# Quantising five query tiles on GpSimd, with x moved ahead in the stream, in a cross-attention and FFN kernel

## The diff under test

Eight x units come first in the stream. Sixteen row sums (before: twelve) go to VectorE, by one `tensor_tensor_reduce` that adds the two halves of a tile and sums the result. The own x tiles 0 to 4 are rounded by GpSimd in three passes (`quantise`), from offsets that ScalarE writes into another buffer (`offset_pool`); VectorE keeps tiles 5 to 7, behind the context tiles. GpSimd's normalisation and mask additions become steps of its list, and all lists have new orders. (The new lists of ScalarE and TensorE are left out here.)

```diff
--- before.py
+++ after.py
@@ -43,64 +43,69 @@
 FP8_MAX = 448.0
 ULP_AT = 2.0 ** 20
 FLOOR = 1.5 * 2.0 ** 14
+CEIL = 2.0 ** 30
 
 X_UNITS = C_UNITS = OWN_U + REST_U
 
-STREAM = list('xcxxx' + 'cxxx' * 4 + 'c' * 11)
+STREAM = list('xxxxxxxxcxxxcxxxcxxccccccccccccc')
 assert STREAM.count('x') == X_UNITS and STREAM.count('c') == C_UNITS
 ORDER = [(w, STREAM[:i].count(w)) for i, w in enumerate(STREAM)]
 REST = [(w, u) for w, u in ORDER if u >= OWN_U]
 
-SUM_VECTOR = [2 * u + 1 for u in range(X_UNITS) if u % 4 != 3]
+SUM_VECTOR = [2 * u + 1 for u in range(X_UNITS)]
 SUM_SCALAR = [c for c in range(NT) if c not in SUM_VECTOR]
 LN_GROUPS = [[0], [1, 2], [3, 4], [5, 6], [7]]
 
 
-QSEQ = ([('x', t) for t in range(3)] + [('c', k) for k in range(KT)] + [('x', t) for t in range(3, TB)])
+X_POOL = [0, 1, 2, 3, 4]
+X_VECTOR = [t for t in range(TB) if t not in X_POOL]
+X_AHEAD = 0
+QSEQ = ([('x', t) for t in X_VECTOR[:X_AHEAD]] + [('c', k) for k in range(KT)]
+        + [('x', t) for t in X_VECTOR[X_AHEAD:]])
 PIECES = [[(0, 3), (3, 3), (6, 2)], [(0, 2), (2, 4), (6, 2)]]
 NP = len(PIECES[0])
 PE_F = PIECES[0][0][1]
 
 
 SCALAR_ORDER = """
...
 """
 VECTOR_ORDER = """
-    sum.1 top.0 sum.3 cabs.0 top.1 sum.5 top.2 top.3 top.4 top.5 cabs.1 top.6 cabs.2 own.0 sum.9
-    cabs.3 top.7 top.8 sum.11 sum.13 top.9 top.10 cabs.4 cabs.5 top.11 top.12 top.13 sum.17 top.14
-    sum.19 top.15 top.16 top.17 top.18 cabs.6 top.19 sum.21 cabs.7 top.20 top.21 sum.25 top.22 top.23
-    cabs.8 top.24 top.25 sum.27 cabs.9 sum.29 top.26 top.27 top.28 top.29 cabs.10 cabs.11 top.30
-    top.31 cabs.12 xtop.0 cabs.13 xmax.0 cabs.14 cabs.15 cabs.16 cabs.17 cabs.18 cabs.19 cabs.20
-    xscale.0 cabs.21 cabs.22 cabs.23 cabs.24 cabs.25 round.x0 cabs.26 cabs.27 less.x0 cabs.28 cabs.29
-    cabs.30 cabs.31 ctop.0 round.x1 cscale.0 less.x1 round.x2 round.c0 less.x2 alpha.0 less.c0
-    round.c1 round.c2 less.c1 round.c3 less.c2 fours.3 round.c4 less.c3 fours.4 less.c4 round.c5
-    round.c6 round.c7 less.c5 twos.3 fours.5 fours.6 less.c6 less.c7 round.x3 round.x4 fours.7 add.0
-    twos.4 add.1 inverse.0 less.x3 twos.5 less.x4 add.2 round.x5 twos.6 twos.7 less.x5 add.3 inverse.1
-    ftop.0 low.0 round.x6 add.4 less.x6 fscale.0 low.1 flow.00 flow.01 flow.02 add.5 inverse.2 low.2
-    result.00 result.01 round.x7 low.3 result.02 less.x7 add.6 low.4 inverse.3 add.7 result.03 ftop.1
-    low.5 result.04 inverse.4 fscale.1 low.6 flow.10 result.05 low.7 flow.11 result.06 flow.12
-    result.07 result.10 result.11 result.12 result.13 result.14 result.15 result.16 result.17
+    sum.1 sum.3 top.0 top.1 top.2 sum.5 top.3 sum.7 top.4 top.5 sum.9 sum.11 top.6 top.7 top.8 top.9
+    top.10 sum.13 cabs.0 top.11 sum.15 top.12 sum.17 cabs.1 own.0 sum.19 top.13 top.14 sum.21 top.15
+    top.16 top.17 cabs.2 cabs.3 sum.23 top.18 top.19 top.20 sum.25 top.21 top.22 top.23 sum.27 top.24
+    top.25 sum.29 top.26 top.27 top.28 sum.31 top.29 top.30 top.31 xtop.0 xmax.0 xscale.0 cabs.4
+    cabs.5 cabs.6 cabs.7 cabs.8 cabs.9 cabs.10 cabs.11 cabs.12 cabs.13 cabs.14 cabs.15 cabs.16 cabs.17
+    cabs.18 cabs.19 cabs.20 cabs.21 cabs.22 cabs.23 cabs.24 cabs.25 cabs.26 cabs.27 cabs.28 cabs.29
+    cabs.30 cabs.31 ctop.0 cscale.0 alpha.0 round.c0 less.c0 round.c1 less.c1 round.c2 less.c2
+    round.c3 round.c4 less.c3 less.c4 round.c5 fours.3 round.c6 less.c5 round.c7 less.c6 less.c7
+    fours.4 twos.3 add.0 add.1 twos.4 inverse.0 fours.5 round.x5 add.2 add.3 less.x5 twos.5 low.0
+    fours.6 inverse.1 fours.7 round.x6 twos.6 twos.7 low.1 less.x6 add.4 round.x7 ftop.0 less.x7 add.5
+    inverse.2 fscale.0 low.2 flow.00 flow.01 flow.02 low.3 result.00 add.6 add.7 result.01 low.4
+    inverse.3 ftop.1 result.02 result.03 fscale.1 low.5 inverse.4 result.04 flow.10 flow.11 low.6
+    result.05 flow.12 low.7 result.06 result.07 result.10 result.11 result.12 result.13 result.14
+    result.15 result.16 result.17
 """
 POOL_ORDER = """
-    rank.1 rank.2 bias.0 rank.3 rank.4 bias.1 rank.5 rank.6 bias.2 bias.3 rank.7 bias.4 bias.5 bias.6
-    bias.7
+    xn.0 xn.1 mask.0 mask.1 xn.2 mask.2 xn.3 mask.3 xn.4 mask.4 xn.5 mask.5 xn.6 mask.6 xn.7 quant.0
+    quant.1 mask.7 quant.2 quant.3 quant.4 rank.1 rank.2 bias.0 rank.3 rank.4 rank.5 rank.6 rank.7
+    bias.1 bias.2 bias.3 bias.4 bias.5 bias.6 bias.7
 """
 TENSOR_ORDER = """
...
 """
 FFN_SEQ = [tuple(int(d) for d in w.split('.')[1]) for w in TENSOR_ORDER.split() if w.startswith('second')]
 F_DVE = [int(w.split('.')[1]) for w in VECTOR_ORDER.split() if w.startswith('fours')]
@@ -201,6 +206,7 @@
         xn_done, xnt_done, masked = (sem(n) for n in ("xn_done", "xnt_done", "masked"))
         xy_done, cy_done, d_done, rounded, q_dve = (
             sem(n) for n in ("xy_done", "cy_done", "d_done", "rounded", "q_dve"))
+        dp_done, pool_step, q_pool = sem("dp_done"), sem("pool_step"), sem("q_pool")
         fs_first = [sem(f"fs_first{h}") for h in range(HALVES)]
         fs_in = [sem(f"fs_in{h}") for h in range(HALVES)]
         ones_ready = sem("ones_ready")
@@ -279,6 +285,10 @@
         def q_done(m):
 
             return q_dve, m + 1
+
+        def x_done(t):
+
+            return (q_pool, X_POOL.index(t) + 1) if t in X_POOL else q_done(QSEQ.index(('x', t)))
 
         def operands(m):
 
@@ -349,12 +359,26 @@
             po.affine_select(out=ident[:, :], in_=ident[:, :], compare_op=ALU.not_equal, fill=1.0, base=0,
                              pattern=[[-1, P]], channel_multiplier=1).then_inc(const_ready, 1)
 
-            po.wait_ge(ra_own, 1)
-            for t in range(TB):
+            def normalise(t):
+                if t == 0:
+                    po.wait_ge(ra_own, 1)
                 po.tensor_scalar(xnT[:, t, :], xo[:, t, :], ra[:, t:t + 1], ta[:, t:t + 1], ALU.mult, ALU.add) \
                     .then_inc(xn_done, 1)
-            po.wait_ge(mask_in, 16)
-            for t in range(TB):
+
+            def quantise(t):
+
+                i = X_POOL.index(t)
+                y, d = xnT[:, t, :], nbuf[:, i % 2, :]
+                po.wait_ge(dp_done, i + 1)
+                po.tensor_scalar(d, d, CEIL, FLOOR, ALU.min, ALU.max).then_inc(pool_step, 1)
+                po.wait_ge(pool_step, 2 * i + 1)
+                po.tensor_tensor(y, d, y, ALU.add).then_inc(pool_step, 1)
+                po.wait_ge(pool_step, 2 * i + 2)
+                po.tensor_tensor(xqT[:, t, :], d, y, ALU.subtract).then_inc(q_pool, 1)
+
+            def add_mask(t):
+                if t == 0:
+                    po.wait_ge(mask_in, 16)
                 po.wait_ge(xn_done, t + 1)
                 po.tensor_tensor(xo[:, t, :], xo[:, t, :], maskb, ALU.add).then_inc(masked, 1)
 
@@ -375,7 +399,7 @@
                 po.wait_ge(n_done, t + 1)
                 po.tensor_tensor(xo[:, t, 0:OWN], xo[:, t, 0:OWN], biasb[:, :], ALU.add).then_inc(biased, 1)
 
-            run_order(POOL_ORDER, {'rank': add_rank, 'bias': add_bias})
+            run_order(POOL_ORDER, {'xn': normalise, 'mask': add_mask, 'quant': quantise, 'rank': add_rank, 'bias': add_bias})
 
         def dev_out(s):
 
@@ -439,6 +463,15 @@
                     act.wait_ge(masked, TB)
                 act.wait_ge(xy_done if what == 'x' else cy_done, i + 1)
                 act.activation(d, y, ACT.Abs, scale=ULP_AT).then_inc(d_done, 1)
+
+            def offset_pool(t):
+                i = X_POOL.index(t)
+                if i == 0:
+                    act.wait_ge(sum_dve, len(SUM_VECTOR))
+                if i >= 2:
+                    act.wait_ge(q_pool, i - 1)
+                act.wait_ge(xy_done, t + 1)
+                act.activation(nbuf[:, i % 2, :], xnT[:, t, :], ACT.Abs, scale=ULP_AT).then_inc(dp_done, 1)
 
             def root(_):
                 act.wait_ge(z_ready, 1)
@@ -469,6 +502,8 @@
             def square(t):
 
                 act.wait_ge(x1_done, t + 1)
+                if t == 0:
+                    act.wait_ge(q_pool, len(X_POOL))
                 if t >= 2:
 
                     act.wait_ge(nt_done, t - 1)
@@ -487,7 +522,7 @@
                 act.wait_ge(nt_done, t + 1)
                 act.activation(nT[:, t, 0, :], ps_t[:, :], ACT.Copy).then_inc(hi_done, 1)
 
-            run_order(SCALAR_ORDER, {'sum': row_sum, 'dev': row_dev, 'rown': own_root, 'rall': all_root, 'root': root, 'yx': scale_x, 'yc': scale_c, 'offset': offset, 'bound': bound_factors, 'fhigh': high_factors,
+            run_order(SCALAR_ORDER, {'sum': row_sum, 'dev': row_dev, 'rown': own_root, 'rall': all_root, 'root': root, 'poffset': offset_pool, 'yx': scale_x, 'yc': scale_c, 'offset': offset, 'bound': bound_factors, 'fhigh': high_factors,
                                      'square': square, 'norm': norm, 'high': high_n})
 
         @block.vector
@@ -509,7 +544,11 @@
             def row_sum(c):
                 src, arrival = x_tile(c)
                 dve.wait_ge(*arrival)
-                dve.tensor_reduce(xsum[:, c:c + 1], src, AX_X, ALU.add).then_inc(sum_dve, 1)
+                i = SUM_VECTOR.index(c)
```

(28 more changed lines are left out.)

## The computation

```python
def quant_dequant(x):                        # one scale for the whole tensor
    scale = 448.0 / jnp.maximum(jnp.max(jnp.abs(x)), 1e-12)
    q = jnp.clip(x * scale, -448.0, 448.0).astype(jnp.float8_e4m3fn)
    return q.astype(jnp.float32) / scale

def reference(x, ctx_2048, mask, factors, bias):   # x, ctx: (4, 1024, 1024); factors: (8, 1024, 1024)
    a = quant_dequant(_layernorm(x))
    w = quant_dequant(ctx_2048)
    x = x + jnp.einsum('bmk,bkn->bmn', a, w) + mask
    mixed = jnp.einsum('btd,rde->bte', _layernorm(x), factors)
    return x + mixed / math.sqrt(8) + bias
```

## Where the time went without the edit

| what | value |
|---|---|
| time, median of 2 runs | 236.08 us (235.63 to 236.54) |
| time of the profiled execution | 236.44 us |
| its span, slowest core (all cores) | 234.5 us (229.9 to 234.5) |
| TensorE busy | 110.8 us (47%) |
| VectorE busy | 181.9 us (78%) |
| ScalarE busy | 131.9 us (56%) |
| GpSimd busy | 51.4 us (22%) |
| DMA | 53.33 MB, mean 227 GB/s |

### One profiled run, no edit

The page is one execution under the profiler, slowest core; times in us unless marked ns, Lnnn a source line. Parts: engine busy times, 40 slices in busy tenths (PEclk is TensorE's granted clock), DMA queues, the critical chain, the costliest instruction groups (busy, mean ns, idle before and its releaser), DMA issues.

```text
span 234.5 us, 2129 instructions; the slowest of 8 cores (229.9 to 234.5 us)
## 1 busy us (share of the span) xinstructions
PE 110.8 (47%) x696; PEld 81.4 (35%) x696; DVE 181.9 (78%) x244; ACT 131.9 (56%) x199; POOL 51.4 (22%) x46
## 2 busy tenths in 40 slices
PE   0000011000000005190597846199778896999995
PEld 0000010000000005180486312035447765888884
DVE  0439669989999999989999999996989766862111
ACT  2639739696998910390299940636665769710000
POOL 1000049999300000000000032051523704200000
PEclk9999999999999999556599997959999999799999
DMA  5999999999999999999999789609999960011111
GB/s 85 291 335 308 270 354 348 334 347 334 352 342 347 331 358 331 338 333 327 335 358 313 266 215 167 115 8 171 166 162 142 182 138 22 25 45 45 48 67 45
DMA packets 10809, 53.33 MB, mean 227 GB/s; under 512 B 1200, under 2 KB 3248, under 8 KB 5808
## 3 DMA queue, kind: packets, MB, share of 16 engines
q1 hardware_dynamic: 8784, 45.88, 59.2%
q0 software_dynamic: 2016, 7.34, 18.6%
HBM read 51.12 MB, written 2.10 MB: 227 GB/s over the span
## 4 chain that ended last, share of the span: by engine, by line
DMA 46%; DVE 22%; PE 15%; ACT 7%; issue 5%; SPq 3%; POOL 1%; ACTq 0%; DVEq 0%; POOLq 0%
DMA wq<-x_rest 20%; DMA fsum<-fac_ranks 15%; PE ps_f L765 13%; DMA stage<-c_rest 6%; DMA wq<-c_rest 5%; DVE cmx L506 5%; DVE ctxo L548 4%; DVE wq L553 4%; DVE sqm L516 1%; DVE stage L616 1%; ACT dscr L441 1%; PE ps_att L697 1%; SPq L309 1%; ACT nbuf L475 1%; ACT ps_att L406 1%
## 5 line engine op out<-in xcount | busy, mean ns | idle before, releaser
L765 PE MATMUL ps_f<-f_hi,xnT 128*128 128x256 f16 x256 | 44.3, 278 | 1.2 <-DVE f_lo L646 1.2
L765 PE MATMUL ps_f<-f_lo,xnT 128*128 128x256 f16 x128 | 35.5, 278 | 0.0
L697 PE MATMUL ps_att<-wq,xqT 128*128 128x512 bf16 x112 | 29.0, 417 | 10.1 <-DVE xqT L553 7.9
L369 POOL DMA_DIRECT2D fsum<-fac_ranks x14 | 12.3, 921 | 97.1 <-DMA ctxo<-fac 75.4
L681 PE MATMUL ps_f<-diag,ones 128*128 128x128 f32 x6 | 1.9, 416 | 59.5 <-DVE diag L564 51.5
L765 PEld LDWEIGHTS ps_f<-f_hi,xnT 128*128 128x128 f16 x256 | 25.5, 100 | 4.8 <-issue 1.4
L516 DVE TENSOR_REDUCE sqm<-ps_att 128x1 f32<-128x1024 f32 x22 | 26.2, 1216 | 0.6 <-ACT ps_att L406 0.6
L668 PE MATMUL ps_t<-ident,xnT 128*128 128x128 f32 x24 | 4.9, 375 | 42.0 <-POOL xnT L354 34.1
L681 PEld LDWEIGHTS ps_f<-diag,ones 128*128 128x128 f32 x6 | 1.3, 272 | 60.0 <-issue 60.0
L654 DVE SCALAR_TENSOR_TENSOR xo<-ps_f,sc,xo 128x256 f32<-128x256 f32 x16 | 7.7, 481 | 18.0 <-PE ps_f L765 17.9
L506 DVE TENSOR_REDUCE cmx<-stage 128x1 f32<-128x1024 f32 x18 | 21.0, 1212 | 0.8 <-DMA stage<-c_rest 0.7
(11 more groups left out here) (126 smaller groups left out, 302.0 us busy)
## 6 DMA issues: line engine op xcount, KB each, us to landing
stage<-c_rest SPq DMA_DIRECT2D x9, 1024.0 KB, 13.3
stage<-x_rest SPq DMA_DIRECT2D x7, 1024.0 KB, 30.9
fsum<-fac_ranks POOLq DMA_DIRECT2D x14, 512.0 KB, 6.1
wq<-x_rest SPq DMA_DIRECT2D x5, 1024.0 KB, 21.8
ctxo<-c_own SPq DMA_DIRECT2D x4, 1024.0 KB, 28.3
stage<-fac SPq DMA_DIRECT2D x4, 1024.0 KB, 19.2
xo<-x_own SPq DMA_DIRECT2D x3, 1024.0 KB, 15.7
wq<-c_rest SPq DMA_DIRECT2D x3, 1024.0 KB, 12.9
```

The lines of the kernel that those rows point to most:

```text
L369: po.dma_start(half(h), fac_ranks[r, h], accum_op=ALU.add).then_inc(fs_in[h], 16)
L697: return pe.matmul(product(t)[0][:, h * H:(h + 1) * H], xqT[:, t, k * P:(k + 1) * P], wq[:, k, h * H:(h + 1) * H], start=(k == 0), stop=(k ...
L765: last = pe.matmul(dst, nT[:, t, s, k * P:(k + 1) * P], ff[:, cb, k, :], start=(k == 0 and i == 0), stop=(k == KT - 1 and i == len(parts) ...
```

## A guess before measuring

VectorE was taken to bound the kernel where the change acts, with the x and context stream just as tight up to about 110 us. Savings of 1.5 + 6 + 3 = 10.5 us gave 225.5 us, range 218.5 to 231.5.

## Timing with the edit

Run time went down by 2.4%.

The changed kernel takes 231.18 us (median of 11 runs, 229.89 to 232.76), the kernel before 236.39 us (median of 10): ratio 0.9763, 95% interval 0.9715 to 0.9811. That is 5.2 us less, half of the 10.5 us forecast, and the time lies just inside the upper end of the range (218.5 to 231.5). The ratio leaves out runs that fell into the chip's slower state, so it is not the quotient of the two medians. By its interval the kernel is faster; whether by over 2% stays open.

The account below looks back on a forecast made before the run.

Parts of the forecast that it names:

- the rounding of five x tiles leaving VectorE: Ten passes, 11.4 us, leave VectorE; GpSimd's 29.6 us for them should be hidden while the context scale is awaited.
- The step that failed first: the context scale: Known at 115.75 us before; expected 1 to 2 us earlier, counted as 1.5, waiting for the same bytes as before.
- GpSimd done near 110 us: With the x scale known near 80 us instead of 97.7, GpSimd finishes its tiles while the context scale is still awaited.
- The stretch behind the context scale: From the scale to the last quantised context tile: 27.75 us before, now 2.2 us of ScalarE steps plus 19.3 us; 6 saved.
- four x passes fewer give that back: Factor sums moved behind the last quantised context tile cost about 4.5 us, which four fewer x passes offset.
- The tail: At the end TensorE sets the time: 384 matmuls, 42 us, with a few microseconds less of waits, counted as 3.
- The rank transfers, forecast some 8 us earlier: Accumulating transfers that began at 156.76 us behind the first bias addition begin some 8 us earlier, without bias additions between.
- The forecast's way to the other side: Last matmuls wait for late rank sums or biases, queued behind GpSimd's new work; the time ends at 239 us.

## Afterwards

### Why the forecast had the direction and half the size

**Main cause: ten VectorE passes moved beside the context maxima.** The forecast put the gain down to the rounding of five x tiles leaving VectorE, hidden on GpSimd behind the context maxima. That is what happened: with these tiles alone put back on VectorE, and the new stream, row sums and orders kept, the kernel took 236.15 us, 1.0018 (0.9970 to 1.0066) of the time before, against 231.18 us for the change. So the new stream, the cheaper row sums and the new orders bring nothing measurable without the move. But the move needs x first: GpSimd's part alone, on the old stream, took 245.35 us, 1.0378 (1.0294 to 1.0462) of the time before. There the x scale comes at 95.2 us on the mean of the cores instead of 80.3, GpSimd works until 131 us on the slowest core, and VectorE's two-operand passes behind the context scale take 2.0 to 3.3 us instead of 1.2: from that scale to the last quantised context tile VectorE needs 35.2 us on the mean, though with three x passes fewer, against 27.8 in the kernel before. In the changed kernel GpSimd's passes run beside maxima, which keep 1.13 us each (18.13 us for 16 on the chain), and end 0.9 to 2.4 us behind them.

The Trainium skill, "SBUF — State Buffer", section "Who interferes with whom", says that a VectorE instruction with two SBUF inputs and a GpSimd instruction that reads SBUF exclude each other for the whole instruction, and that `tensor_reduce` never contends on trn2. The traces agree: maxima undisturbed at 1.13 us, two-operand passes up to 3.34 us.

**The step that failed first: the context scale.** The forecast had it 1.5 us earlier, since "the same bytes" would set it. It came 2.8 us later on the mean of the cores (116.4 against 113.6; 1.7 us on the slowest cores). Two things were missed, about 1.4 us each:

- VectorE's queue held up the transfers. With 28 of 32 context maxima queued behind the x scale, VectorE needs 28 x 1.13 = 31.6 us from 81.3 us on, and the ring slots stay full until it gets to them: the transfers pause near 88 us (131 GB/s in one slice), and on the chain the last transfer of context starts only at 99.5 us, when the 16th of these maxima ends, and lands at 111.2. On the mean the last tile landed at 110.4 us, 1.5 us later than before. With these maxima over half a tile VectorE waited for tiles again, the last one landed at 108.8 us and the scale came at 113.6. Both are as early as before and no earlier (108.9 and 113.6): with the queue gone, the transfers still gave none of the 1.5 us forecast.
- GpSimd's last pass blocks VectorE's small write of the diagonal: 0.72 to 2.24 us on all eight cores instead of 0.29. The forecast had GpSimd done near 110 us; it ended at 115.5 on the slowest core, as its first pass began at 83.8 us and a mask addition of 2.4 us lay among the tiles. With that addition moved ahead of the five tiles the write took 0.29 us, and the scale came 1.5 us earlier.

**The stretch behind the context scale: right.** The forecast had 6 us less from the scale to the last quantised context tile; measured were 5.4 us (22.3 against 27.8). To the first addition it is 7.8 us (24.6 against 32.4), since two x passes that lay between these two events are gone from there as well.

**Wrong again: "four x passes fewer give that back".** From the first addition to the first FFN matmul the forecast had no change; measured were 4.9 us more (32.5 against 27.6). Behind the last quantised context tile there are indeed four x passes fewer, six instead of ten, but not in this stretch: two of the ten lay ahead of the first addition, and the two of the last tile lay behind the first FFN matmul and now lie ahead of it. So both kernels have six x passes here, while three first-level factor sums (1.14 us each), one more addition to x, one more low part and one more layer-norm step now lie in it as well. This stretch on the slowest core of the kernel before and of the changed one (busy PE, PEld, DVE, ACT, POOL, granted clock, DMA share, GB/s):

```profile
147.30:176.70 29.40, 20.32 (x93) 9.97 (x92) 26.12 (x50) 18.06 (x28) 8.71 (x9) 0.88 0.73 126
```

```profile
141.90:174.80 32.90, 27.92 (x130) 15.46 (x131) 31.38 (x62) 21.33 (x33) 10.54 (x11) 0.90 0.94 165
```

VectorE has 5.3 us more to do and is busy for 31.38 of 32.90 us. On the mean of the cores the first FFN matmul starts no earlier than before (173.5 against 173.6 us).

**The tail: undersized, and for another reason.** Forecast 3 us less by fewer waits of TensorE, measured 5.0 us (51.2 against 56.2). The waits did not shrink: TensorE is idle for 2.5 us in this last stretch on the mean of the cores, 2.3 us before. Its busy time fell, from 53.3 to 48.2 us, mainly because the eighth product's 16 matmuls (3.6 us) and a transpose of 8 (1.0 us) now run ahead of the first FFN matmul. So part of what the tail gained is work moved into the stretch ahead, which VectorE filled. The rank transfers, forecast some 8 us earlier, last landed 6.1 us earlier (184.3 against 190.5 us). Sum: +2.8 - 7.8 + 4.9 - 5.0 = -5.1 us, where the forecast had -1.5 - 6 + 0 - 3. The four misses, +4.3, -1.8, +4.9 and -2.0 us, are as large as the gain. That the time still fell inside the range is in part luck, as the tail's gain came for another reason.

**What holds further gains back.** The forecast's way to the other side, late rank sums and biases ahead of the last matmuls, did not bring its 239 us, but it holds back gains from upstream. With the context scale 1.5 us earlier (one mask addition ahead of the five tiles) the first FFN matmul came 1.8 us earlier, the last rank transfer 0.8 us and the end 0.3 us. With the scale 2.8 us earlier (maxima over half a tile) the end came 1.3 us earlier. In both the last stretch grew, to 52.7 and 52.9 us from 51.2. TensorE's idle time in it, most of it at a transpose and at the second factor scale, was 3.1 and 3.8 us on the mean instead of 2.5; its busy time on the same 418 matmuls was 49.0 and 48.5 us instead of 48.2, at a lower granted clock in the first case (0.935 instead of 0.961). In the changed kernel the three cores at a clock of 1.00 (2.4 GHz), numbers 0, 2 and 3, needed 48.9 to 49.7 us for this stretch, the other five, at 0.93 to 0.95, 50.6 to 54.5 us. Leaving out two rank transfers cut TensorE's idle time to 1.7 us and the stretch to 49.3 us, but the end came no earlier (224.9 against 224.7 us), as the bias additions then held VectorE up ahead of the first FFN matmul. So late biases and rank sums are shown to make these waits; that the waits also lower the clock is likely, not shown, since some cores waited as long and kept 1.00.

### What to carry to other kernels

Work moved from VectorE to GpSimd was free here only while VectorE ran reductions, and not beside its two-operand passes; reorder the stream so that the two meet there, and look at the small operations at the edge as well. When operations are moved behind a barrier, count them: a queue that was bound by transfers can hold them up itself. And add up an engine's passes stretch by stretch, since what leaves one stretch is often only filled by what was behind it.

### What the hardware showed that was not expected

- Small operations can wait as long for GpSimd as whole tiles do: a 128x1 operation on two tensors took 2.15 us and one of 128x2 took 3.10 us, instead of 0.16 us. Of those on one tensor, a 128x2 one took 2.13 us instead of 0.16, and a 128x1 one, between two that waited, 0.14 us.
- Both sides stretch when two-operand passes of VectorE and GpSimd alternate: VectorE's from 1.21 to 3.34 us, GpSimd's from 2.35 to 3.23 us.
- With two waits of TensorE of 0.8 to 2.0 us each, some 3 us apart among the FFN matmuls, the granted clock was 0.50 (1.2 GHz) for 3.4 to 6.8 us around or just behind the second, on all eight cores of the kernel with one mask addition moved. With the second wait alone, of 1.3 to 1.8 us, six of the changed kernel's cores had no such stretch.
